# A pre-norm block of gated scan and channel mix: half a first chunk, contiguous weights, mixes moved up, last sums on GpSimd

## The edit

There are four parts. Only tiles 0 and 1 are loaded at once, tiles 2 and 3 from GpSimd's queue between the first weights; odd tiles are normalised on VectorE (`odd`) and even ones on ScalarE, with their shift formed on GpSimd. The first chunk is computed in two halves of 256 tokens, and the transposes of tiles 2 and 3 stand between them. The attention weights are laid out in DRAM chunk by chunk. The first mix of block 0 stands a chunk of attention earlier; for that `xk`, `xr` and `dif` get other addresses. The last block's sums of product and residual go from VectorE to GpSimd, all but the last 256 columns.

```diff
-    out = [("tr", t) for t in range(NT)]
+    out = [("tr", 0), ("tr", 1)] + [(w, 0) for w in ATT] + [("tr", 2), ("tr", 3)]
...
+                def first(w, h):                    # TensorE
+                    if h == 0:
+                        pe.wait_ge(s_w0[w], 16)
+                    cols = slice(256 * h, 256 * h + 256)
+                    for kc in range(NC):
+                        if w == 0:
+                            pe.wait_ge(d_gam, NC * h + kc + 1)
+                        ins = nc.tensor.matmul(
+                            bank(ATT[w], 0)[:, cols],
+                            wA[:, 0, w, kc * 128:(kc + 1) * 128], xhat[0][:, kc, cols],
+                            start=(kc == 0), stop=(kc == NC - 1))
+                    if h == 1:
+                        ins.then_inc(p_done[ATT[w]], 1)
...
+                    if (kind, n) == ("tr", NT - 1):
+                        for w in range(5):
+                            first(w, 1)
...
+                def odd(m):                         # VectorE
+                    nc.vector.tensor_scalar(
+                        st1[1][:, :], src[:, :], mv1[:, 2 * p:2 * p + 1],
+                        rs1[:, p:p + 1], OP.subtract, OP.mult).then_inc(d_odd, 1)
...
                 ln1(0)
                 ln1(1)
-                shift0(0)
+                odd(1)
                 ln1(2)
-                shift0(1)
+                gamma0(0)
                 ln1(3)
-                shift0(2)
-                shift0(3)
-                gamma(0)
+                odd(3)
+                gamma0(1)
...
-                    elif c == 2:
+                    elif c == 1:
                         column(0)
-                    elif 3 <= c <= 6:
-                        mix(2 * (c - 3))
-                        mix(2 * (c - 3) + 1)
+                    elif 2 <= c <= 6:
+                        for i in ((0,), (1, 2), (3, 4), (5, 6), (7,))[c - 2]:
+                            mix(i)
...
-                            if b == NB - 1:
-                                dve.wait_ge(d_rv, 2 * m + h + 1)
-                                nc.vector.tensor_add(
-                                    rv, rv, xres[t][:, h * 512:(h + 1) * 512]
-                                ).then_inc(d_out, 1)
...
+                pool.wait_ge(s_xres[0], 16)         # GpSimd
+                weights(0, 0)
+                tokens(xres[2], 2, s_x23[0])
+                weights(0, 1)
                 root1(0)
-                weights(0, 0)
+                shift(0)
                 root1(1)
-                weights(0, 1)
-                root1(2)
+                tokens(xres[3], 3, s_x23[1])
                 weights(0, 2)
-                root1(3)
                 weights(0, 3)
                 weights(0, 4)
-                for c in range(1, NC):
+                root1(2)
+                shift(2)
+                pieces(1)
+                root1(3)
+                for c in range(2, NC):
...
+                for i in range(2 * NT):
+                    t, h = i // 2, i % 2
+                    cols = slice(h * 512, 768 if i == 2 * NT - 1 else (h + 1) * 512)
+                    pool.wait_ge(d_rv, 2 * NT * (NB - 1) + i + 1)
+                    nc.gpsimd.tensor_add(r_sb[t][:, cols], r_sb[t][:, cols],
+                                         xres[t][:, cols]).then_inc(g_out, 1)
...
-    wa_d = nc.dram_tensor("watt", [128, NC, 5, D], F32, kind="ExternalInput")
+    wka_d = nc.dram_tensor("wka", [NC, 128, 2, D], F32, kind="ExternalInput")
+    wvgq_d = nc.dram_tensor("wvgq", [NC, 128, 3, D], F32, kind="ExternalInput")
```

More of the change, by code:

```diff
@@ L43 @@
 A_XH2 = (A_WA, A_WA + 7 * CH)
-A_XK = (A_WA + CH, A_WA + 5 * CH)
-A_XR = (A_WA + 2 * CH, A_WA + 6 * CH)
-A_DIF = A_WA + 3 * CH
+A_XK = (A_XHAT, A_WA + 5 * CH)
+A_XR = (A_WA + CH, A_WA + 6 * CH)
+A_DIF = A_XLN
 A_RELU = A_DIF + 2 * 2048
@@ L52, in groups @@
 def groups():
-    out = [("tr", t) for t in range(NT)]
+    out = [("tr", 0), ("tr", 1)] + [(w, 0) for w in ATT] + [("tr", 2), ("tr", 3)]
     for b in range(NB):
         for c in range(NC):
-            out += [(w, NC * b + c) for w in ATT]
+            if b > 0 or c > 0:
+                out += [(w, NC * b + c) for w in ATT]
             if b == 0 and c == NC - 2:
@@ L153, in build_program @@
         s_xln = [sem("xln%d" % i) for i in range(2)]
+        s_x23 = [sem("x23_%d" % i) for i in range(2)]
         s_xb1 = [sem("xb1_%d" % i) for i in range(NT)]
@@ L173, in build_program @@
         d_bn1, d_bn2, d_ve1, d_ve2 = sem("d_bn1"), sem("d_bn2"), sem("d_ve1"), sem("d_ve2")
-        d_nb, d_ap1, d_ap2, d_gam = sem("d_nb"), sem("d_ap1"), sem("d_ap2"), sem("d_gam")
+        d_odd = sem("d_odd")
+        d_ap1, d_ap2, d_gam = sem("d_ap1"), sem("d_ap2"), sem("d_gam")
         d_kv, d_scan, d_gs, d_t, d_y2 = sem("d_kv"), sem("d_scan"), sem("d_gs"), sem("d_t"), sem("d_y2")
@@ L180, in build_program @@
         g_half, g_rs1, g_rs2, g_cy = sem("g_half"), sem("g_rs1"), sem("g_rs2"), sem("g_cy")
+        g_sh, g_out = sem("g_sh"), sem("g_out")
         read = {"tr": a_ev, "k": a_k, "a": a_a, "v": d_kv, "g": d_gs, "q": d_t,
@@ L200, in _ @@
                             pe.wait_ge(s_id, 16)
-                        pe.wait_ge(a_ap, n + 1)
+                        if n % 2 == 0:
+                            pe.wait_ge(a_ap, n // 2 + 1)
+                        else:
+                            pe.wait_ge(d_odd, n // 2 + 1)
                         pb = pp[BANK[(kind, n)]].bitcast(BF16)
@@ L209, in _ @@
                         w = ATT.index(kind)
-                        if b == 0 and c == 0:
-                            pe.wait_ge(s_w0[w], 16)
-                        elif b == 0 and w == 0:
+                        if n == 0:
+                            first(w, 0)
+                            continue
+                        if b == 0 and w == 0:
                             pe.wait_ge(s_wka[c - 1], 16)
@@ L217, in _ @@
                             if c == 0 and w == 0:
-                                pe.wait_ge(d_gam, NC * b + kc + 1)
+                                pe.wait_ge(d_gam, NC * (b + 1) + kc + 1)
                             ins = nc.tensor.matmul(
@@ L279, in apply0 @@
                 def apply0(m):
-                    act.wait_ge(d_nb, m + 1)
+                    act.wait_ge(g_sh, m // 2 + 1)
                     if m >= 2:
@@ L297, in take @@
                         src[:, :].rearrange("p (c l) -> p c l", c=NC)).then_inc(a_ev, 1)
-                for t in (1, 3):
-                    nc.scalar.dma_start(xres[t][:, :], x_d[t * 128:(t + 1) * 128, :]
-                                        ).then_inc(s_xres[t], 16)
                 nc.scalar.dma_start(gam[:, :], gam_d[:, :]).then_inc(s_gam, 16)
@@ L306, in _ @@
                 apply0(0)
-                apply0(1)
                 take(0)
+                take(1)
                 apply0(2)
-                take(1)
-                apply0(3)
                 take(2)
@@ L330, in _ @@
                         apply0(NT + 2)
-                        apply0(NT + 3)
                     act.wait_ge(p_done["g"], n + 1)
@@ L336, in _ @@
                                          ).then_inc(a_g, 1)
-                    if n == NC - 2:
-                        apply0(NT + 1)
                     if n == NC - 1:
@@ L381, in ln1 @@
                     if m < NT:
-                        dve.wait_ge(s_xres[m], 16)
+                        dve.wait_ge(s_xres[m] if m < 2 else s_x23[m - 2], 16)
                         src = xres[m]
@@ L392, in ln1 @@
                     if NT <= m < 3 * NT:
-                        dve.wait_ge(a_ap, m - NT + 1)
+                        dve.wait_ge(d_odd if m % 2 else a_ap, (m - NT) // 2 + 1)
                     elif m >= 3 * NT:
@@ L397, in ln1 @@
                             (D + EPS) / D, EPS * EPS / D)
-                def shift0(m):
+                def odd(m):
                     p = m % 4
                     dve.wait_ge(g_rs1, m + 1)
-                    nc.vector.scalar_tensor_tensor(
-                        sh1[:, p:p + 1], mv1[:, 2 * p:2 * p + 1], -1.0,
-                        rs1[:, p:p + 1], OP.mult, OP.mult).then_inc(d_nb, 1)
+                    if m >= 2:
+                        dve.wait_ge(p_done["tr"], m - 1)
+                    src = xres[m] if m < NT else xb1[m - NT]
+                    nc.vector.tensor_scalar(
+                        st1[1][:, :], src[:, :], mv1[:, 2 * p:2 * p + 1],
+                        rs1[:, p:p + 1], OP.subtract, OP.mult).then_inc(d_odd, 1)
                 def apply1(j):
@@ L417, in apply1, with gamma0 @@
                         rs1[:, q:q + 1], OP.subtract, OP.mult).then_inc(d_ap1, 1)
+                def gamma0(h):
+                    dve.wait_ge(s_gam, 16)
+                    dve.wait_ge(a_ev, 2 * h + 2)
+                    for kc in range(NC):
+                        part = xhat[0][:, kc, 256 * h:256 * h + 256]
+                        nc.vector.tensor_scalar_mul(
```

(88 more changed lines are left out.)

## The program it belongs to

```python
x = x + attn(layernorm(x)); x = x + ffn(layernorm(x))     # x: (8, 2048, 1024)
# attn: x is scaled by its inverse RMS and gamma
q, k, v, g = x @ wq, x @ wk, x @ wv, x @ wg
a  = sigmoid(x @ wa)
y  = scan over tokens of  s[t] = a[t] * s[t-1] + (k * v)[t]
out = (q * y * silu(g)) @ wo
# ffn: x_prev is x moved by one token
xr = mu_r * x + (1 - mu_r) * x_prev;  xk = mu_k * x + (1 - mu_k) * x_prev
out = sigmoid(xr @ W_r.T) * (square(relu(xk @ W_k.T)) @ W_v.T)
```

## The kernel as it stood

| what | before |
|---|---|
| time, median of 3 runs | 531.67 us (531.06 to 532.05) |
| the profiled execution's own time | 531.91 us |
| its span, slowest of 8 cores | 530.3 us (the cores: 526.4 to 530.3) |
| PE busy | 503.7 us (95%) |
| DVE busy | 333.6 us (63%) |
| ACT busy | 113.5 us (21%) |
| POOL busy | 78.5 us (15%) |
| DMA moved | 59.24 MB, mean 112 GB/s |

### Profiler output for the unedited kernel

One profiled execution on the slowest core, in us unless ns is written; L12 is line 12 of the kernel. 1 busy time (PEld: TensorE's weight loads), 2 busy tenths in 40 slices (PEclk: granted clock), 3 DMA queues, 4 the chain that ended last, 5 costly groups with the idle time before them and its releaser, 6 DMA issues.

```text
span 530.3 us, 7432 instructions; the slowest of 8 cores (526.4 to 530.3 us)
## 1 busy us (share of the span) xinstructions
PE 503.7 (95%) x2329; PEld 231.4 (44%) x2376; DVE 333.6 (63%) x558; ACT 113.5 (21%) x178; POOL 78.5 (15%) x134
## 2 busy tenths in 40 slices
PE   0699999999999999999999999989999999999997
PEld 0344445444444444444444444434444444444443
DVE  3335458687757578666668539968874575585144
ACT  2512126302121201221200221210212212311310
POOL 2800001012112011211102000002221021022000
PEclk9999999999999999999999999999999999999999
DMA  7999999537757216776404991281664465055022
GB/s 171 129 165 171 163 251 178 128 138 194 142 122 164 35 80 184 186 94 114 60 40 180 219 118 20 40 100 41 127 87 66 62 99 80 1 80 80 1 79 79
DMA packets 45109, 59.24 MB, mean 112 GB/s; under 512 B 28048, under 2 KB 28304, under 8 KB 44944
## 3 DMA queue, kind: packets, MB, share of 16 engines
q0 software_dynamic: 10512, 27.30, 33.8%
q1 hardware_dynamic: 34128, 30.42, 22.3%
q10 hardware_dynamic: 432, 1.05, 0.7%
HBM read 52.51 MB, written 18.87 MB: 135 GB/s over the span
## 4 chain that ended last, share of the span: by engine, by line
PE 79%; DVE 8%; issue 4%; SPq 3%; DMA 3%; ACT 1%; POOL 0%; DVEq 0%; ACTq 0%; POOLq 0%
PE pp L219 38%; PE pp L242 10%; PE pp L253 10%; PE pp L271 10%; PE pp L231 10%; SPq L759 3%; DVE bn L371 2%; DMA xh<-h 2%; DMA xres<-x 1%; DVE dif L529 1%; DVE xr L534 1%; ACT xhat L295 1%; DVE k_sb L459 1%; ACT st L285 1%; DVE k_sb L436 0%
## 5 line engine op out<-in xcount | busy, mean ns | idle before, releaser
L219 PE MATMUL pp<-xhat,wA 128*128 128x512 bf16 x1254 | 278.5, 381 | 3.5 <-DVE xhat L428 2.1
L219 PEld LDWEIGHTS pp<-xhat,wA 128*128 128x128 bf16 x1280 | 125.5, 98 | 154.9 <-issue 6.8
L253 PE MATMUL pp<-wr_sb,xr 128*128 128x512 bf16 x250 | 57.5, 379 | 0.3
L242 PE MATMUL pp<-xk,wk_sb 128*128 128x512 bf16 x250 | 55.7, 379 | 2.0 <-DVE xk L531 1.7
L271 PE MATMUL pp<-wv_sb,kact 128*128 128x512 bf16 x244 | 55.9, 379 | 0.2
L231 PE MATMUL pp<-wo_sb,y 128*128 128x512 bf16 x251 | 55.6, 379 | 0.3
L436 DVE TENSOR_TENSOR k_sb<-pp,k_sb 128x512 f32<-128x512 f32 x32 | 22.0, 688 | 52.6 <-PE pp L219 52.6
L624 POOL TENSOR_TENSOR scr<-scr 128x1 f32<-128x1 f32 x32 | 27.4, 858 | 140.5 <-DVE scr L376 140.5
L321 ACT COPY k_sb<-pp 128x512 f32<-128x512 f32 x32 | 18.8, 586 | 131.1 <-PE pp L219 120.0
L602 DVE TENSOR_TENSOR r_sb<-pp,r_sb 128x512 f32<-128x512 f32 x31 | 21.4, 691 | 28.4 <-PE pp L271 28.4
L242 PEld LDWEIGHTS pp<-xk,wk_sb 128*128 128x128 bf16 x256 | 25.0, 98 | 32.2 <-issue 2.2
(11 more groups left out here) (45 smaller groups left out, 297.5 us busy)
## 6 DMA issues: line engine op xcount, KB each, us to landing
xres<-x SPq DMA_DIRECT2D x14, 512.0 KB, 9.5
out<-xres SPq DMA_DIRECT2D x12, 512.0 KB, 2.6
out<-r_sb POOLq DMA_DIRECT2D x24, 256.0 KB, 4.1
wA<-watt POOLq DMA_DIRECT2D x7, 768.0 KB, 36.0
xln<-x SPq DMA_DIRECT2D x8, 512.0 KB, 5.9
h<-st SPq DMA_DIRECT2D x16, 256.0 KB, 2.1
wA<-watt POOLq DMA_DIRECT2D x7, 512.0 KB, 31.1
xb<-x POOLq DMA_DIRECT2D x4, 512.0 KB, 52.1
```

Of the source, the lines that this page charges most:

```text
L219: ins = nc.tensor.matmul(p, wA[:, c, w, kc * 128:(kc + 1) * 128], xhat[b % 2][:, kc, :], start=(kc == 0), stop=(kc == NC - 1))
L242: ins = nc.tensor.matmul(p, wk[:, c, kc * 128:(kc + 1) * 128], xk[b % 2][:, kc, :], start=(kc == 0), stop=(kc == NC - 1))
L253: ins = nc.tensor.matmul(p, xr[b % 2][:, kc, t * 128:(t + 1) * 128], wr[:, kc, h * 512:(h + 1) * 512], start=(kc == 0), stop=(kc == NC - 1))
```

## Expected

The prediction took TensorE as nearly without a gap from about 22 us, so only its start, its wait before the channel mix and the tail count: 531.7 - 2.5 + 1.2 - 0.3 = 530.1 us, range 526.8 to 533.8.

## On the chip

The edit cost 0.73% of the run time.

The changed kernel takes 535.16 us (median of 9 runs, 533.1 to 538.29) against 531.34 us for the kernel before (530.95 to 532.08): ratio 1.0073, 95% interval 1.0058 to 1.0088. It is slower by 0.7%, some 3.8 us. On the chip of the experiments further down, some executions had the cores of one die at a lower clock and took 564 to 636 us; the times given there leave these out.

The account below looks back on a forecast made before the run.

Parts of the forecast that it names:

- start and tail: First chunk and end of the kernel: gains of about 2.5 us and 0.3 us.
- The step on the mixes: Block 0's first mix: 4 us later from one more attention chunk, transposes 2 to 3 us earlier, net loss about 1.2 us.
- The start's gain of 2.5 us: First chunk in halves: chunk 0 ends near 28 us, against 30.8 before; gain about 2.5 us, at most 4.5.
- the price of a half: First chunk: a half of five groups, 40 matmuls at half of 0.215 us, is about 4.3 us of TensorE work.
- The tail: After the last matmul: the sum off VectorE starts the last product earlier, about 0.3 us gained if GpSimd finishes in time.
- a way to 534 us: Strongest opposing case: transposes land no earlier, all 4 us paid, fifth weight piece holds the start's gain to 1.5 us.

## Afterwards

### Why the prediction was wrong: an order that waits, and a first half priced at full clock

The forecast was a little faster, 530.1 us; the kernel became slower, 535.16 against 531.34 us. The forecast was a sum of three terms: 2.8 us gained by start and tail, 1.2 us lost by the mixes. On the chip of the experiments the kernel before took 531.5 us. With the mixes alone moved it took 534.8 us, a loss of 3.3 us; with everything changed but the mixes, 530.9 us, a gain of 0.6 us. Both sides of the sum failed.

**The main cause is the earlier first mix.** VectorE works in order, and the first mix now stands a chunk of attention ahead of where it stood, while the transposed loads that it reads are issued no earlier. In the changed kernel VectorE waits up to 13.2 us for them (11.57 on the slowest core), and the attention that it used to do in that time comes behind. From the first mix to the second phase's first matmul it is then 32.4 us on every core bound by it, instead of 28.5. With the new order kept and the transposed loads issued ahead of 2 MB of other loads, the time is 531.2 us: the wait for the landing is what costs, not the order by itself.

**The step on the mixes had the right mechanism and the wrong size.** The prediction said 4 us for the additional chunk (measured 3.95), and 2 to 3 us back because a weight load of GpSimd's queue now waits and leaves the transposed loads more of the DMA engines. They did come sooner: behind their first issue the first mix began 22.5 us later before and 20.0 after, in the mean of the six cores whose first mix waited before; that the weight load is the reason no run shows by itself. On the slowest core of each profile this delay fell from 24.38 to 20.85 us, but the loads were issued 1.33 us later (295.18 against 293.85). On all eight cores after they are issued 260.9 to 261.5 us behind the start of chunk 1, and chunk 1 was late on this core, so the start that was to gain time lost some here. 3.95 - 3.53 + 1.33 gives the 1.75 us by which the slowest start of the second phase moved, from 346.69 to 348.44, where 1.2 net was predicted on top of an earlier start; on three cores of eight it was at 348.0 or later.

**The price of the clock was missing.** On the slowest core the granted clock fell to 0.50 after TensorE's wait of 2.47 us, and the first 32 matmuls of the second phase took 8.75 us instead of 7.07: 1.68 us more. The growth of the span, 3.5 us, is those 1.75, those 1.68 and 0.05 from the tail. With the mixes alone moved the slowest core paid the same 1.68 us. What the clock did varies: two other cores with waits of 2.15 and 3.15 us ran on at 1.00.

**The start's gain of 2.5 us did not come.** The first chunk now runs in two halves of 256 tokens. The step that failed is the price of a half, 4.3 us, and with it the end of chunk 0 before, put at 30.8. Both were taken from matmuls at full clock. The matmuls of chunk 0 before were already slow: from 23.4 us on their weight loads come 0.43 us apart for some microseconds, twice the 0.215 us of later stretches, and chunk 1 started near 33.1, not at 30.8. This is the weight load view of TensorE in the kernel before, core 0:

```profile
24.25 0.15 PEld L219 LDWEIGHTS pp<-xhat,wA 128*128 128x128 bf16 x1 [0.28 <-issue]
24.68 0.15 PEld L219 LDWEIGHTS pp<-xhat,wA 128*128 128x128 bf16 x1 [0.28 <-issue]
25.11 0.15 PEld L219 LDWEIGHTS pp<-xhat,wA 128*128 128x128 bf16 x1 [0.28 <-issue]
```

The granted clock reads 1.00 there; that these matmuls ran at the lower level is read from their spacing. The halves put a gap of TensorE between them (2.1 us on the slowest core, while tiles 2 and 3 are copied and scaled), and on that core the slow stretch is paid twice: 6.70 and 6.80 us, with a granted clock down to 0.50 in the second. In the mean of the eight cores the first half starts at 16.5 instead of 21.8 us, the second at 26.3 where 23 to 25 was predicted. One reason that the rows show is an order that waits once more: VectorE scales tiles 0 and 1 only behind the statistics of tile 2, and waited 0.4 to 3.6 us for that tile's load; no run shows what this alone costs. Chunk 1 reaches the same point at 34.32 instead of 34.45 in the mean. The start is the same in the runs with the mixes put back and with the transposed loads first, where this mean is 33.42 and 33.91; but the latest of the eight cores reaches it at 35.30 to 35.89 in the three, against 35.75 before. With matmuls filling TensorE's gaps in chunk 0 the second half fell from 6.25 to 5.10 us in the mean, its granted clock on core 0 rose from 0.58 to 1.00, and the kernel with the old mixes went from 530.9 to 529.4 us. So part of the lost gain is the clock; the rest is the later second half.

**The tail gained nothing.** The prediction put 0.3 us on a last product that starts earlier. On the slowest core it did start 0.11 us behind the last matmul instead of 0.63. But the last sum, still on VectorE, took 0.79 instead of 0.42 us beside GpSimd's sum, and the store behind it closes the span 3.9 us after the last matmul in both kernels. The Trainium skill, in "SBUF — State Buffer", section "SBUF: two separate sides", says that a VectorE operation with two SBUF inputs and a GpSimd operation that reads SBUF lock each other out for a whole instruction; the 0.79 against 0.42 us goes the same way, and the products beside GpSimd's sum, with one input in PSUM, kept their 0.42 us.

The prediction also named a way to 534 us: loads that land no earlier, all 4 us paid, and a start that gains 1.5. That is near the measured time by another sum: the loads did come sooner behind their issue, and what made up for it is the start without a gain and the clock.

What stays open: why the transposed loads take from 16 to 22.6 us on cores that run the same program, and why a wait of similar length costs the clock on one core and not on another. No run varied these alone.

### What to carry to other kernels

On an engine that works in order, moving work up is worth something only if its input is there: look at what ended the idle time before it, and if that was a transfer, move the transfer, not its reader. Judge a wait by the slowest core, not by the mean. And price the first matmuls after a gap from rows at the clock that they had: splitting a first chunk to start early can buy a second gap and a second slow stretch.

### What the runs showed of the hardware that was not expected

- A wait of TensorE of 2.11 us between the halves of the first chunk, and of 2.47 and 3.14 us ahead of the second phase, was followed by a granted clock of 0.50; waits of 2.15 and 3.15 us ahead of the second phase on other cores were not, and neither were waits of 2.11 and 2.19 us between the halves on two cores, whose second half took 5.17 and 5.06 us. In the two cases ahead of the second phase the stretch in which the matmuls resume still reads 0.93 and 0.90, the next one 0.50, and it added 1.68 us to 32 matmuls.
- In the kernel before the granted clock reads 1.00 from 22 to 28 us, where weight loads come 0.43 us apart; there the spacing tells the speed and the record does not.
- GpSimd's sum of 128x512 in float32 took 1.26 us where VectorE's took 0.69 us.
- With four loads of 512 KB issued ahead of the transposed loads, the first mix came 19.6 us behind the first issue of these in the mean, and 13.5 us with the four behind them: 6 us or more, since in the second case VectorE, not the landing, came last on some cores.
